# Attention and expert kernel on eight cores: even-parity key columns copied on chip, the fixed key columns loaded first, the query fill shared by two engines

## The chip, the cores and the metric

One Trainium2 chip; the kernel runs on all 8 of its cores, each on its own eighth of the sequences, with no exchange between them. The metric is the device time of the slowest core in microseconds (us).

## What is computed

`x` holds 32 sequences of 256 rows of 128 numbers. The output is x + attention(LN(x)) + experts(LN(x)), where LN is a layer norm without weights.

```python
q, k, v = xn @ Wq.T, xn @ Wk.T, xn @ Wv.T          # 16 heads of 8
k_pad, v_pad = concat([last_k, k]), concat([last_v, v])   # 63 fixed rows ahead
idx = arange(l)[:, None] + arange(64)[None, :]      # each query sees its last 64 keys
scores = einsum('blhd,blwhd->blwh', q, k_pad[:, idx]) * dh ** -0.5
out = einsum('blwh,blwhd->blhd', softmax(scores, axis=2), v_pad[:, idx]) @ Wo.T
...
# experts: sigmoid router, the best 4 of 8 groups, then the best 8 of 32 experts, weights
# divided by their sum and times 2.5; every expert is down(silu(gate(h)) * up(h)); one shared one
```

## The kernel before

Each core has 4 sequences, that is 1024 rows, in two blocks (b = 0, 1) of 512 columns or 2 sequences (s = 0, 1). The expert work is a row of 34 units: n = 2j + b is expert pair j (16 pairs and the shared one) of block b. A unit is `gate(n)` and `up(n)` on TensorE (each three 128x512 products, L575 to L577: high and low parts of the numbers), a silu on ScalarE (L956), a product on VectorE (`hidden_up`, L1186), a weighting on VectorE (`hidden_weighted`, L1196), a split into a high part on ScalarE (L964) and a low part on GpSimd (L505), and `down(n)` on TensorE. All engines go through the units in the same order, and each engine runs its own list strictly in that order. Between the units stands the attention work. The tables at L66 to L134 say at which unit: `V_AT` the value products, `MAX_FROM = {8: 0, 19: 1}` the score maxima of block 0 from unit 8 on and of block 1 from unit 19 on, two groups k (of 16) a unit, and `ATT_AT = {18: 0, 33: 1}` the attention itself (scores, exp, weighted values), in the middle of the two units 18 and 33.

The scores need the queries and keys in a stacked layout. Queries and keys are split into three bf16 parts (QP and KP: ScalarE L883 and L889, VectorE L1090, GpSimd L500), stored to memory by SyncE (`store_parts`, L399) in 6 copies a head row, and loaded back as 48 partitions (6 parts times 8 numbers of a head) by 16 heads by columns: `load_stacks` (L413 to L423) into QS (queries, L418) and KS (keys). KS has two parities, because a window of 64 queries looks at 128 keys that begin at a multiple of 64 and TensorE takes blocks of 128: parity 1 holds the columns of the sequence as they are (L422, 1024 bytes in a run for block 0), parity 0 holds them shifted by 64 (L420, one load for each sequence, 384 bytes in a run), and its first 64 columns are the fixed keys (`load_key_init`, L429, 128 bytes in a run). Row 48 on of both hold constants: QS is filled with a part of the identity by ScalarE (`fill_queries`, L936, two halves), KS with the band mask by VectorE (`fill_keys`, L1044, four quarters).

SyncE's list is, in this order: the inputs; the parts of the fixed keys (L456); `store_parts(0)`; the wait for these stores, for the query fill and for the key fill; `load_stacks(0, 0, SEQ)`; `load_key_init()`; `store_parts(1)`; the residual loads (L468); then, inside unit 18, for each sequence a move of three rows (L475) and `load_stacks(1, s, s + 1)`, as soon as the scores of block 0 have read what lies there.

```python
    MAX_FROM = {8: 0, 19: 1}
    ATT_AT = {18: 0, 33: 1}
                if k == 0 or b > 0 and k % (NT * NG // SEQ) == 0:
                    pe.wait_ge(s_stk[b][s], 16 * NSTK[b])
                    pe.wait_ge(s_kis, 16 * SEQ)
```

TensorE's `max_scores` (L629) waits there for the stacks, VectorE's `maxima` (L1161) reduces the result. VectorE's routing is six functions, `route_groups` to `route_parts` (L1102 to L1159), called one after each of the units 0 to 5 (L1253, L1266). After unit 7 VectorE makes the third-part inputs of block 1 (`front_rest`, L1269). After the units 18 and 33 it divides the attention by its sums in three pieces (`normalise`, L1198).

Of the kernel before, what the change touches and what calls it, by code (L numbers as in the profile page):

```python
# [9 lines left out]
def attention_and_experts(nc: bass.Bass, x, x_t, w_front, k_init_t, v_init, gate_bias, w_experts, out):  # L10
# [9 lines left out]
    P = PART  # L20
    NBLK, _, TB = x_t.shape
    NT = TB // P
# [96 lines left out]
    MAX_FROM = {8: 0, 19: 1}  # L119
    MAX_STEP = 2  # L120
# [16 lines left out]
    with ctx:  # L137
# [108 lines left out]
        s_qfill = sem("query_stack_filled")  # L246
        s_kmask = sem("key_mask_stored")
# [50 lines left out]
        NSTK = (2 + SEQ, 3 + 1)  # L298
# [92 lines left out]
        def _(sp):  # L391
# [21 lines left out]
            def load_stacks(b, s0, s1):  # L413

                own = slice(s0 * L, s1 * L)
                sem = s_stk[b][s0]
                keys = stacked(k_dram[b])
                sp.dma_start(QS[0:M_ROW, :, own], stacked(q_dram[b])[:, :, own]).then_inc(sem, 16)  # L418
                for s in range(s0, s1):
                    sp.dma_start(KS[0:M_ROW, 0, :, s, WIN:L],  # L420
                                 keys[:, :, s * L:(s + 1) * L - WIN]).then_inc(sem, 16)
                sp.dma_start(KS[0:M_ROW, 1, :, s0:s1, :].rearrange("p h s r -> p h (s r)"),  # L422
                             keys[:, :, own]).then_inc(sem, 16)  # L423
# [34 lines left out]

            sp.wait_ge(s_pst[0], 16 * NPST)
            sp.wait_ge(s_qfill, 2)  # L460
            sp.wait_ge(s_kmask, KEY_FILLS)
            load_stacks(0, 0, SEQ)
            load_key_init()
# [20 lines left out]
        def _(pool):  # L484
# [42 lines left out]
            pool.memset(V[:, 0:NU // 2, :], 0.0).then_inc(s_vz, 1)  # L527
# [10 lines left out]
            pool.memset(V[:, NU // 2:NU, :], 0.0).then_inc(s_vz, 1)  # L538
# [20 lines left out]
        def _(pe):  # L559
# [69 lines left out]
            def max_scores(b, k):  # L629
# [4 lines left out]
                if k == 0 or b > 0 and k % (NT * NG // SEQ) == 0:  # L634

                    pe.wait_ge(s_stk[b][s], 16 * NSTK[b])
                    pe.wait_ge(s_kis, 16 * SEQ)
# [199 lines left out]
        def _(act):  # L837
# [140 lines left out]
            fill_queries(H // 2, H)  # L978
# [49 lines left out]
        def _(dve):  # L1028
# [8 lines left out]

            def fill_keys(quarter):

                if quarter == 0:  # L1040
# [5 lines left out]
                              .broadcast_to([P, heads * SEQ, L])).then_inc(s_kmask, 1)  # L1046

# [173 lines left out]
            def finish(b):  # L1221
# [11 lines left out]
                            AX.XY, ALU.max)  # L1233
            front_variance(0)
# [18 lines left out]
            routing = (route_groups, route_top_groups, route_group_mask, route_experts, route_weights, route_parts)  # L1253
            for n in range(UNITS):
# [16 lines left out]
                if n in ATT_AT:  # L1271
                    for piece in range(NP):
                        normalise(ATT_AT[n], piece)
            for b in range(NBLK):
                finish(b)
# [45 lines left out]
```

## Time and profile before

| | us |
|---|---|
| median of 3 runs | 172.7 (172.39 to 172.71) |
| the profiled execution, its time | 171.77 |
| the same, span of its slowest core (core 0) | 170.0 |
| span of the other cores | 167.6 to 168.9 |
| TensorE busy | 140.5 (83%) |
| VectorE busy | 113.1 (67%) |
| ScalarE busy | 95.4 (56%) |
| GpSimd busy | 75.8 (45%) |

The profile is of one execution on its slowest core. Times in its rows count from the span's start. PE is TensorE's matmuls, PEld its weight loads, DVE VectorE, ACT ScalarE, POOL GpSimd, SPq the queue of SyncE that issues transfers. A name such as L642 is a line of the kernel, and "out<-in" are the program's names for what is written and read. "Idle before, releaser" is how long the engine stood still and what ended it.

### The profile page before, as it was taken

What the parts mean: (1) busy time and instruction counts of PE and PEld (TensorE: products, weight loads), DVE (VectorE), ACT (ScalarE), POOL (GpSimd) and SP (SyncE); (2) the same over time, 40 slices, a digit from 0 to 9 for tenths busy, and PEclk for the clock granted to TensorE, in tenths of its full rate; (3) what the DMA queues carried; (4) which work ended last, traced back from release to release, by engine and by line L of the source; (5) the groups of instructions that cost most, each with busy time, mean ns of one, the idle gap of its engine ahead of it and who ended that gap; (6) DMA issues with size and microseconds to landing.
All of it is one profiled execution on the core that took longest, in us unless ns stands there. A gap on an engine that the chain in (4) does not pass through costs nothing.

```text
span 170.0 us, 3824 instructions; the slowest of 8 cores (167.6 to 170.0 us)
## 1 busy us (share of the span) xinstructions
PE 140.5 (83%) x1490; PEld 101.5 (60%) x1490; DVE 113.1 (67%) x264; ACT 95.4 (56%) x172; POOL 75.8 (45%) x78
## 2 busy tenths in 40 slices
PE   6949889670099999897999339999999999989981
PEld 6838657340076676565657236766767777657750
DVE  2957899990049978946448904976788356644993
ACT  8997886454015553469748901233355556968830
POOL 7737670405005458358654600073345074466630
PEclk9978999998559999999999965999999999999997
DMA  7713769999986011012009999130010000000003
GB/s 159 198 36 89 247 181 140 110 127 147 262 247 182 0 20 74 0 23 87 4 6 141 119 129 120 13 96 0 2 50 0 7 5 0 4 4 2 4 4 123
DMA packets 16512, 13.44 MB, mean 79 GB/s; under 512 B 6511, under 2 KB 14574, under 8 KB 16494
## 3 DMA queue, kind: packets, MB, share of 16 engines
q1 hardware_dynamic: 15486, 10.64, 36.8%
q10 hardware_dynamic: 1008, 2.56, 5.7%
q8 instruction: 12, 0.20, 0.5%
q14 instruction: 6, 0.05, 0.1%
HBM read 9.27 MB, written 3.77 MB: 77 GB/s over the span
## 4 chain that ended last, share of the span: by engine, by line
PE 53%; DVE 12%; ACT 10%; DMA 9%; issue 6%; SPq 6%; POOL 2%; DVEq 0%; ACTq 0%
DMA KS<-ki_dram 8%; PE pR L575 7%; PE pR L576 7%; PE pR L577 7%; PE pO L575 5%; PE pF L642 5%; PE pR L756 4%; PE pC L679 4%; ACT QS L936 4%; PE pO L577 3%; PE pO L576 3%; DVE HID L1196 3%; SPq L429 2%; DVE RD L1218 2%; PE pF L733 2%
## 5 line engine op out<-in xcount | busy, mean ns | idle before, releaser
L505 POOL TENSOR_TENSOR HL<-HID,HH 128x512 fp32r<-128x512 f32 x34 | 43.7, 1285 | 55.9 <-ACT HH L964 55.9
L956 ACT ACTIVATE SG<-pR 128x512 f32<-128x512 f32 x34 | 20.2, 596 | 54.2 <-PE pR L577 54.1
L575 PE MATMUL pR<-xh,gu_hi 128*128 128x512 f32 x68 | 32.8, 483 | 3.5 <-DVE HID L1186 2.9
L1186 DVE TENSOR_TENSOR HID<-pR,SG 128x512 f32<-128x512 f32 x34 | 23.4, 690 | 15.6 <-PE pR L577 7.9
L1165 DVE TENSOR_REDUCE NM<-pF 128x4 f32<-128x512 f32 x32 | 20.5, 683 | 11.7 <-PE pF L642 11.7
L1196 DVE TENSOR_TENSOR HID<-HID,pC 128x512 f32<-128x512 f32 x32 | 21.8, 681 | 9.8 <-PE pC L679 9.8
L576 PE MATMUL pR<-xl,gu_hi 128*128 128x512 f32 x68 | 27.6, 406 | 0.0
L577 PE MATMUL pR<-xh,gu_lo 128*128 128x512 f32 x68 | 27.5, 404 | 0.0
L964 ACT ACTIVATE HH<-HID 128x512 fp32r<-128x512 f32 x34 | 21.5, 633 | 1.2
L972 ACT ACTIVATE PT<-pF 128x512 f32<-128x512 f32 x32 | 17.4, 596 | 7.4 <-PE pF L733 7.4
L489 POOL TENSOR_TENSOR gu_lo<-w_raw,gu_hi 128x512 fp32r<-128x512 f32 (+1 forms) x9 | 11.0, 1222 | 20.8 <-ACT gu_hi L854 20.8
L642 PE MATMUL pF<-KS,QS 128*64 128x128 bf16 x256 | 11.3, 237 | 8.6 <-DMA KS<-ki_dram 8.6
L575 PEld LDWEIGHTS pR<-xh,gu_hi 128*128 128x128 f32 x68 | 13.4, 197 | 8.1 <-issue 4.5
L642 PEld LDWEIGHTS pF<-KS,QS 128*64 128x64 bf16 x256 | 8.6, 120 | 14.8 <-issue 14.8
L575 PE MATMUL pO<-HH,d_hi 128*128 128x512 f32 x34 | 16.3, 479 | 0.0
L756 PE MATMUL pR<-PT,V 128*32 128x64 f32 x512 | 11.3, 233 | 5.3 <-issue 5.3
L577 PEld LDWEIGHTS pR<-xh,gu_lo 128*128 128x128 f32 x68 | 13.2, 194 | 3.2
L576 PEld LDWEIGHTS pR<-xl,gu_hi 128*128 128x128 f32 x68 | 13.3, 196 | 2.0
L679 PE MATMUL pC<-CTP,SEL 96*128 96x512 bf16 x32 | 12.5, 390 | 2.1 <-DVE HID L1196 2.1
L577 PE MATMUL pO<-HH,d_lo 128*128 128x512 f32 x34 | 13.7, 402 | 0.0
L576 PE MATMUL pO<-HL,d_hi 128*128 128x512 f32 x34 | 13.6, 401 | 0.0
L756 PEld LDWEIGHTS pR<-PT,V 128*32 128x32 f32 x512 | 8.6, 117 | 7.9 <-issue 7.5
(138 smaller groups left out, 207.1 us busy)
## 6 DMA issues: line engine op xcount, KB each, us to landing
w_raw<-w_experts ACTq DMA_DIRECT2D x6, 384.0 KB, 3.4
KS<-k_dram SPq DMA_DIRECT2D x4, 288.0 KB, 13.1
k_dram<-KP SPq DMA_DIRECT2D x4, 256.0 KB, 3.6
w_raw<-w_experts SPq DMA_DIRECT2D x2, 384.0 KB, 6.7
q_dram<-QP SPq DMA_DIRECT2D x2, 384.0 KB, 6.6
QS<-q_dram SPq DMA_DIRECT2D x1, 768.0 KB, 9.8
KS<-k_dram SPq DMA_DIRECT2D x1, 768.0 KB, 19.3
QS<-q_dram SPq DMA_DIRECT2D x2, 384.0 KB
```

Of the source, the lines that this page charges most:

```text
L505: pool.tensor_tensor(HL[:, n % HH_SLOTS, :], HID[:, n % HID_SLOTS, :], HH[:, n % HH_SLOTS, :].bitcast(f32), ALU.subtract).then_inc(s_hl, 1)
L575: nc.tensor.matmul(dst, hi, m_hi, start=start, stop=False)
L576: nc.tensor.matmul(dst, hi, m_lo, start=False, stop=False)
L577: return nc.tensor.matmul(dst, lo, m_hi, start=False, stop=stop)
L642: last = nc.tensor.matmul(dst[half * WIN:(half + 1) * WIN, i * P:(i + 1) * P], QS[:, h, q0:q0 + WIN], KS[:, half, h, s, c * P:(c + 1) * P] ...
L679: nc.tensor.matmul(pC[:, :], SEL[:, j * P:(j + 1) * P], CTP[:, b * TB:(b + 1) * TB], start=True, stop=True).then_inc(s_cb, 1)
L756: last = nc.tensor.matmul(dst[32 * g:32 * g + 32, cols], V[:, u, v0:v0 + HG * DH], p, start=i % 2 == 0, stop=i % 2 == 1)
L956: nc.scalar.activation(silu_at(n), gate_bank(n)[:, :], ACT.Silu).then_inc(s_sg, 1)
L964: nc.scalar.activation(HH[:, n % HH_SLOTS, :], HID[:, n % HID_SLOTS, :], copy).then_inc(s_hh, 1)
L1165: v.tensor_reduce(NM[:, t, hg * HG:(hg + 1) * HG], front("max", b, k)[:, :].rearrange("p (h r) -> p h r", h=HG), AX.X, ALU.max, negate=Tru ...
L1186: v.tensor_tensor(HID[:, n % HID_SLOTS, :], up_bank(n)[:, :], silu_at(n), ALU.mult).then_inc(s_h1, 1)
L1196: v.tensor_tensor(h, h, pC[:, :], ALU.mult).then_inc(s_hid, 1)
```

## The change

It has four parts. (1) `load_stacks` no longer loads parity 0 of the keys; VectorE copies it from parity 1 (`copy_keys`, 48 partitions by 16 heads by 192 columns in bf16, one copy for each sequence of each block): both copies of block 0 at the end of VectorE's unit 7, those of block 1 at the end of the units 18 and 20. TensorE waits for them in `max_scores`. (2) `load_key_init` stands ahead of `load_stacks` in SyncE's list, and ahead of the wait for the stores. (3) The second half of the query fill goes from ScalarE to VectorE. (4) `route_groups` is called ahead of unit 0, so every later routing function comes one unit earlier; GpSimd's two clearings of V are split 3 to 5 instead of 4 to 4.

```diff
--- before.py
+++ after.py
@@ -117,6 +117,7 @@
     V_AT = {3: (0, 0), 4: (0, 1), 27: (1, 0), 28: (1, 1)}
     ROWS_AT = {8: [("c", 0)], 16: [("m", 0)], 28: [("m", 1)]}
     MAX_FROM = {8: 0, 19: 1}
+    KEYS_AT = {7: [(0, 0), (0, 1)], 18: [(1, 0)], 20: [(1, 1)]}
     MAX_STEP = 2
     MAX_AT = {n + i: (b, MAX_STEP * i, MAX_STEP * (i + 1))
               for n, b in MAX_FROM.items() for i in range(NT * NG // MAX_STEP)}
@@ -244,6 +245,7 @@
         s_const = sem("pool_constants")
         s_identb = sem("identity_bf16_done")
         s_qfill = sem("query_stack_filled")
+        s_keven = sem("even_key_columns_copied")
         s_kmask = sem("key_mask_stored")
         s_kiz = sem("key_init_cleared")
         s_qkh = sem("qk_weights_high")
@@ -295,7 +297,7 @@
         s_os = sem("out_stored")
         s_dve = sem("dve_chain")
 
-        NSTK = (2 + SEQ, 3 + 1)
+        NSTK = (2, 3)
         KEY_FILLS = 4
         NPST = sum(len(rows) for rows in Q_ROWS + K_ROWS)
         HALF = HG * DH // 2
@@ -416,9 +418,6 @@
                 sem = s_stk[b][s0]
                 keys = stacked(k_dram[b])
                 sp.dma_start(QS[0:M_ROW, :, own], stacked(q_dram[b])[:, :, own]).then_inc(sem, 16)
-                for s in range(s0, s1):
-                    sp.dma_start(KS[0:M_ROW, 0, :, s, WIN:L],
-                                 keys[:, :, s * L:(s + 1) * L - WIN]).then_inc(sem, 16)
                 sp.dma_start(KS[0:M_ROW, 1, :, s0:s1, :].rearrange("p h s r -> p h (s r)"),
                              keys[:, :, own]).then_inc(sem, 16)
 
@@ -456,11 +455,11 @@
                 store_rows(ki_dram, kip, a, K_ROWS[a], s_kid)
             store_parts(0)
 
+            sp.wait_ge(s_kmask, KEY_FILLS)
+            load_key_init()
+            sp.wait_ge(s_qfill, 2)
             sp.wait_ge(s_pst[0], 16 * NPST)
-            sp.wait_ge(s_qfill, 2)
-            sp.wait_ge(s_kmask, KEY_FILLS)
             load_stacks(0, 0, SEQ)
-            load_key_init()
             store_parts(1)
 
             sp.wait_ge(*filled("x", NBLK - 1))
@@ -524,7 +523,7 @@
             pool.wait_ge(s_mask, 3)
             pool.memset(maskb[32:MASK_ROW, :], 1.0).then_inc(s_mask, 2)
             pool.wait_ge(s_mask, 5)
-            pool.memset(V[:, 0:NU // 2, :], 0.0).then_inc(s_vz, 1)
+            pool.memset(V[:, 0:3, :], 0.0).then_inc(s_vz, 1)
             pool.wait_ge(s_const, 1)
             front_rstd(0)
             front_rstd(1)
@@ -535,7 +534,7 @@
             weights_low(1)
             front_part3(0, 0)
             front_part3(0, 1)
-            pool.memset(V[:, NU // 2:NU, :], 0.0).then_inc(s_vz, 1)
+            pool.memset(V[:, 3:NU, :], 0.0).then_inc(s_vz, 1)
             pool.wait_ge(s_vz, 2)
             for i in range(HG):
                 d0 = (i * DH + HALF) % (2 * HALF)
@@ -631,10 +630,12 @@
                 dst = fill("max", b, k)
                 t, hg = divmod(k, NG)
                 s, c = divmod(t, L // P)
-                if k == 0 or b > 0 and k % (NT * NG // SEQ) == 0:
-
-                    pe.wait_ge(s_stk[b][s], 16 * NSTK[b])
+                if k % (NT * NG // SEQ) == 0:
+                    if b > 0 or s == 0:
+                        pe.wait_ge(s_stk[b][s], 16 * NSTK[b])
                     pe.wait_ge(s_kis, 16 * SEQ)
+
+                    pe.wait_ge(s_keven, SEQ * b + s + 1)
                 for i in range(HG):
                     h = hg * HG + i
                     for half in range(2):
@@ -975,7 +976,6 @@
             act.wait_ge(s_kiz, 1)
             nc.scalar.activation(first[:, :], ki[:, 0:1], ACT.Sigmoid)
             fill_queries(0, H // 2)
-            fill_queries(H // 2, H)
             act.wait_ge(s_wf, 16)
             nc.scalar.activation(qk_hi[:, :], WF[:, 0:2 * P], copy).then_inc(s_qkh, 1)
             front_norm(1)
@@ -1035,6 +1035,13 @@
                 ins.then_inc(s_dve, 1)
                 dve.wait_ge(s_dve, chain["k"])
 
+            def fill_queries(h0, h1):
+
+                dve.wait_ge(s_identb, 1)
+                v.tensor_copy(QS[:, h0:h1, :].rearrange("p h (c q) -> p (h c) q", q=WIN),
+                              identb[:, MASK_ROW:P].rearrange("p (a q) -> p a q", a=1)
+                              .broadcast_to([P, (h1 - h0) * NT * 2, WIN])).then_inc(s_qfill, 1)
+
             def fill_keys(quarter):
 
                 if quarter == 0:
@@ -1044,6 +1051,11 @@
                 v.tensor_copy(KS[:, odd, h0:h0 + heads, :, :].rearrange("p h s r -> p (h s) r"),
                               maskb[:, :].rearrange("p (a r) -> p a r", a=1)
                               .broadcast_to([P, heads * SEQ, L])).then_inc(s_kmask, 1)
+
+            def copy_keys(b, s):
+
+                dve.wait_ge(s_stk[b][s if b > 0 else 0], 16 * NSTK[b])
+                v.tensor_copy(KS[0:M_ROW, 0, :, s, WIN:L], KS[0:M_ROW, 1, :, s, 0:L - WIN]).then_inc(s_keven, 1)
 
             def front_variance(b):
                 tiles = range(b * NT, (b + 1) * NT)
@@ -1231,6 +1243,7 @@
             v.tensor_copy(identb[:, :], ident[:, :]).then_inc(s_identb, 1)
             v.tensor_reduce(upper[:, :], ident[:, :].rearrange("p (g y) -> p g y", y=2 * HALF)[:, :, HALF:2 * HALF],
                             AX.XY, ALU.max)
+            fill_queries(H // 2, H)
             front_variance(0)
             front_variance(1)
             front_norm(0)
@@ -1250,7 +1263,8 @@
             fill_keys(2)
             fill_keys(3)
             route_scores()
-            routing = (route_groups, route_top_groups, route_group_mask, route_experts, route_weights, route_parts)
+            route_groups()
+            routing = (route_top_groups, route_group_mask, route_experts, route_weights, route_parts)
             for n in range(UNITS):
                 for use in beside[n]:
                     if use[0] == "max":
@@ -1271,6 +1285,9 @@
                 if n in ATT_AT:
                     for piece in range(NP):
                         normalise(ATT_AT[n], piece)
+                if n in KEYS_AT:
+                    for b, s in KEYS_AT[n]:
+                        copy_keys(b, s)
             for b in range(NBLK):
                 finish(b)
 
```

## Rows read from the trace of the kernel before

**Rows 1.** The page: granted clock of the span, in 40 slices of 4.25 us

```profile
PEclk9978999998559999999999965999999999999997
```

**Rows 2.** Timeline, VectorE at the end of unit 7, TensorE's first score group: start us, us, what

```profile
37.62 0.68 DVE L1090 SCALAR_TENSOR_TENSOR QKF<-pO,KP 128x512 f32<-128x512 f32 x1
...
46.60 1.06 PE L642 MATMUL pF<-KS,QS 128*64 128x128 bf16 x16 [8.57 <-DMA KS<-ki_dram]
```

**Rows 3.** Timeline of SyncE's queue, which issues the transfers

```profile
21.51 0.32 SPq L399 DMA_DIRECT2D k_dram<-KP  x1
23.66 0.33 SPq L418 DMA_DIRECT2D QS<-q_dram  x1
24.03 2.08 SPq L420 DMA_DIRECT2D KS<-k_dram  x2
...
29.46 6.40 SPq L429 DMA_DIRECT2D KS<-ki_dram  x2
```

**Rows 4.** Transfers of 32 to 34, 44 to 46 and 96 to 98 us: queue, packets, MB, share

```profile
q1 hardware_dynamic: 603, 0.23, 137.6%
...
q1 hardware_dynamic: 1123, 0.50, 123.3%
...
q8 instruction: 1, 0.02, 5.6%
```

**Rows 5.** Windows of 1 us: PE, PEld, DVE, ACT, POOL busy; granted clock, DMA share, GB/s

```profile
23.00:24.00 1.00, 0.47 (x3) 0.04 (x1) 0.97 (x5) 1.00 (x2) 0.94 (x4) 1.00 0.12 39
...
41.00:42.00 1.00, 0.00 (x0) 0.00 (x0) 0.00 (x0) 0.00 (x0) 0.07 (x1) 0.64 0.97 142
...
51.00:52.00 1.00, 1.00 (x13) 0.76 (x10) 0.86 (x2) 0.98 (x3) 0.24 (x1) 0.74 0.95 313
...
99.00:100.00 1.00, 0.00 (x0) 0.00 (x0) 0.00 (x0) 0.00 (x0) 0.00 (x0) 0.65 1.19 138
...
106.00:107.00 1.00, 1.00 (x15) 0.84 (x12) 0.96 (x3) 0.21 (x1) 0.00 (x0) 0.94 0.56 65
```

**Rows 6.** Timeline around the end of unit 18, VectorE and TensorE

```profile
100.33 1.08 PE L756 MATMUL pR<-PT,V 128*32 128x64 f32 x32 [5.25 <-issue]
104.07 0.29 DVE L1213 COPY RD<-pR 128x128 f32<-128x128 f32 x1 [6.10 <-PE pR L756]
...
105.50 0.91 PE L642 MATMUL pF<-KS,QS 128*64 128x128 bf16 x16
...
106.66 1.28 DVE L1165 TENSOR_REDUCE NM<-pF 128x4 f32<-128x512 f32 x2
```

**Rows 7.** Timeline of the start, all engines; in brackets the idle time and its releaser

```profile
2.15 7.11 ACT L936 ACTIVATE QS<-ident 128x4096 bf16<-128x4096 f32 x2
3.37 1.91 POOL L527 MEMSET V<- 128x2176 f32 x1
3.62 0.87 DVE L1053 BATCH_NORM_STATS2 stats<-X 128x6 f32<-128x128 f32 x4 [1.76 <-DMA X<-x]
5.45 2.22 POOL L495 TENSOR_TENSOR rstd<-veps,half_neg 128x4 f32<-128x4 f32 x2 [0.17 <-DVE veps L1059]
7.70 0.16 DVE L1074 SCALAR_TENSOR_TENSOR shift<-mv,rstd 128x4 f32<-128x4 f32 x1
9.47 1.63 ACT L862 ACTIVATE X<-X,shift,rstd 128x128 f32<-128x128 f32 x4
```

**Rows 8.** Groups of VectorE's instructions by shape: busy us, mean ns, idle before

```profile
L1186 DVE TENSOR_TENSOR HID<-pR,SG 128x512 f32<-128x512 f32 x34 | 23.4, 690 | 15.6 <-PE pR L577 7.9 <-issue 6.6 <-DVE SB_ L1099 0.6
...
L1044 DVE COPY KS<-maskb 128x4096 bf16<-128x4096 bf16 x4 | 4.7, 1219 | 0.0
```

**Rows 9.** Timeline of GpSimd: the same subtraction beside VectorE's fill and without it

```profile
9.64 1.08 POOL L533 TENSOR_TENSOR qk_lo<-WF,qk_hi 128x256 fp32r<-128x256 f32 x1 [1.97 <-ACT qk_hi L980]
...
13.41 0.73 POOL L489 TENSOR_TENSOR d_lo<-w_raw,d_hi 128x256 fp32r<-128x256 f32 x1
```

**Rows 10.** Weight loads from ScalarE's queue (L843), us from issue to landing

```profile
DMA to landing us min/median/max: 2.6/3.2/15.0
```

## The prediction

> **What bounds the kernel now.** I read the 40-slice rows first. TensorE is busy 83% of the span, and its granted clock has two lows after the start, at slices 11 and 12 (42 to 51 us) and 24 and 25 (98 to 106 us) [rows 1]. So I looked for what stood ahead of each. In the timeline TensorE does nothing for 8.57 us until 46.60 us and then begins the first score group, released by a load of fixed keys [rows 2]; it came there at 38.0, and VectorE was done at 38.3. This wait ends in SyncE's queue: the last store of parts is issued at 21.51, the stack loads begin at 23.66 (queries, then the two parity-0 loads, then parity 1), and the fixed keys come behind them all, at 29.46 [rows 3]. All these bytes land one after the other until 46.5 [rows 3, 4]. The second hole is other: TensorE stands still for 5.25 us until 100.33, put down to "issue", that is to nothing the profile shows [rows 6]. One packet of the instruction queue falls in 96 to 98 us, in the middle of the stack loads of block 1 [rows 4]; I read the hole as TensorE out of instructions, the fetch being behind these loads. What follows each hole is slow too: the clock falls to its lower level, 1.2 GHz, about 3.3 us after work stopped (0.64 in the window 41 to 42, so at 41.3) and about 4.2 us after it stopped the other time (0.65 in 99 to 100), and is back at 2.4 GHz only at 51.5 (0.74 in its window) and 106.1 (0.94) [rows 5]. Elsewhere TensorE is the engine that sets the pace.
>
> **The start (part 3).** ScalarE fills the queries until 9.26, and only then normalises block 1, at 9.47, though the shift that this needs was there at 7.86 [rows 7]. With one fill of 3.6 us less it waits for the shift instead: 1.6 us earlier, of which I take 1.5, as ScalarE is without a gap from there to the parts of block 0. VectorE's half is like the key fill, 4096 columns in bf16, 1.22 us [rows 8]. It goes into the 1.76 us in which VectorE waits for x [rows 7], so it costs nothing; without that cover 1.2. SyncE's whole chain moves with it: the last store at 20.0, its landing at 22.15. GpSimd's fill of V begins at 3.37 for 1.91 us and shrinks by a quarter, 0.5 us; its power of the variance waits only for VectorE at 5.45 [rows 7]. The part of it moved to the second clearing stands where GpSimd had nothing due, so nothing.
> GpSimd's subtraction of 128x256 took 1.08 us beside VectorE's fill and 0.73 alone [rows 9]: a bf16 copy of VectorE holds GpSimd up. Here the new fill (1.9 to 3.1) lies beside GpSimd's mask steps, which the shorter clearing makes good by 0.5 of at most 1.2; I take no loss, with 0.6 as bound. The Trainium skill, "SBUF — State Buffer", section "Who interferes with whom", says that such a copy takes the shared port pair for the whole instruction and the other engine fully blocks; by that the start would lose the full 0.6 of the bound.
>
> **The loads of block 0 (parts 1, 2).** In 32 to 34 us, in which mainly parity-0 loads ran, the queue moved 0.23 MB, 0.115 MB a us [rows 4]. The two loads are 2 x 288 KB = 0.59 MB: 5.1 us less (bounds 3.5 and 6). The fixed keys are 2 x 768 = 1536 packets; at the 1123 packets in 2 us of 44 to 46 [rows 4] that is 2.7 us. They no longer follow the stacks but fall into the gap between the last store and the first stack load, where the engines are nearly idle (share 0.12 in 23 to 24) [rows 5]; the gap has room for 1.5, so 1.2 remain ahead of the stacks. Landing: 46.5 - 1.5 - 5.1 - 2.7 + 1.2 = 38.4. SyncE's issues: two loads fewer, which is 2.08 us of its time [rows 3]; the two of the fixed keys are issued before the landing of the stores that it waits for anyway, and `store_parts(1)` comes out earlier behind them, with nobody waiting.
> **The copies.** 48x3072 in bf16. The nearest row is the fill, 4096 elements of the same two types in 1.22 us [rows 8], so 0.91 each. The far bound is the rate of a product of 512 floats in 0.69 us [rows 8], 4.1 us each. I take 0.91. First copy 38.4 to 39.3, so TensorE begins at 39.4 in place of 46.6: -7.2, the 1.5 of the start in it. VectorE stands at this wait ahead of its maxima, but TensorE has nothing to give it then, as it waits for the same loads. The second copy delays the first maxima by some 0.3. Part 4 reorders the routing; VectorE's sum up to unit 7 stays, so nothing (bounds -0.5 and +0.5).
> **The clock after it.** TensorE would come to the wait at about 36.8 and stand for 2.6 us, less than the 3.3 after which it fell [rows 2, 5]. From 46.6 to 51.5 it ran at half clock; half of 4.9 is 2.4, and I take 2.0, as VectorE has its own work there: -2.0.
> **The hole at 95 us.** Of the loads behind which the fetch stands the parity-0 one, 288 KB or 0.29 MB, goes: 2.6 us at the rate above. I take -2.2 (bounds 0 and the whole 5.25). Then 3.0 remain, less than either time after which the clock fell, and the half clock from 100.33 to 106.1 goes as well: half of 5.8, taken as -2.7.
> **The end of unit 18.** The new wait that costs: the copy stands behind the third piece of the division. VectorE has this piece from 104.07 to 106.7 and then the maxima at 106.66; TensorE had begun their scores at 105.50 [rows 6]. Now VectorE copies to 107.6, and only then TensorE may begin the scores, and all in its list behind them, the output projection and `up(19)` too, comes later: 0.91 of copy and about 1.1 for what was done beside the division: +2.0 (bounds 0.9 and 5.2, with a slow copy). The copy at unit 20 lies in a stretch paced by TensorE: +0.3 (0 to 4.1).
>
> Sum: -7.2 + 0.3 - 2.0 - 2.2 - 2.7 + 2.0 + 0.3 = -11.5. The profiled execution took 171.77, so 160.3; the median of 172.7 stands 0.9 above it, which gives **161.2 us**.
>
> **Rivals.**
> (A) The forecast, 161.2, its own range 157.5 to 163.5. Chance 0.5.
> (B) The hole at 95 us stays as it is, because the fetch waits for the turn of its queue and not for the bytes ahead of it. Then 4.9 are missing: 166.1. A weight load took 15.0 us to land in the worst case and 3.2 in the middle one [rows 10], which speaks for a delay that grows with the bytes queued; that there is but one packet to see speaks for neither. Chance 0.28. The Trainium skill, "DMA: Bandwidth & Descriptors", section "Queues, rings and completion order", says that an engine goes round its queues packet by packet; by that neither the fetch nor the weights would wait for the stacks to drain, and the loads that go would shorten nothing there, which is this case.
> (C) The loads of block 0 gain less, landing at 40.5, as all eight cores read the memory at once. TensorE then stands for 4.7 us, the clock falls as before: 161.2 + 2.1 + 2.0 = 165.3, and with (B) 170.2. For it: the rate of these loads varied (0.23 and 0.50 MB in 2 us [rows 4]). Chance 0.14.
> (D) The loads removed don't set the landing; parity 1 lands as late as it did, less the 1.5 of the start. The first stage gives 0.6, no clock is won there, unit 18 costs 2.3: 172.7 - 0.6 + 2.3 = 174.4 if the hole stays, 169.5 if not. Against it: the transfers ran without a gap. Chance 0.03.
> (E) Slower: the copy runs at the slow rate, 4.1 us. Each us of copy beyond 0.91 counts four times: twice at unit 7, where both stand ahead of the maxima, and once each at units 18 and 20. 3.2 x 4 = 12.8, and the clock of the first stage is not won: 161.2 + 12.8 + 2.0 = 176.0. It decides from about 3.3 us a copy, (11.5 - 2.0) / 4 + 0.91. Against it: types and runs are like those of the fill; for it: the fill reads one row again and again, the copy reads 48 rows of its own. Chance 0.05.
>
> **The numbers.** 0.2%, that is 0.35 us, is about what a measurement tells from no change. Faster: A, B, C and half of D, 0.94. Slower: E and half of D, 0.05; 0.01 for the same. The range takes in A with its bounds and B, and the milder form of C: 157.5 to 168.0, which leaves out (B) with (C), D, E, and unknown costs in B.
>
> **What would show it.** In the profile after: ScalarE's block-1 normalisation near 7.9; the first score group near 39.4, released by a VectorE copy of 0.9 us; no low clock in 40 to 50; the idle time ahead of the weighted values near 90 us down from 5.25 to about 3 with the clock at 1.0 after it; a new wait of TensorE for the copy of some 2 us at the end of unit 18. Wrong would be: a copy over 2 us, stacks landing after 41, or the hole unchanged.

## The result, and the profile after

The changed kernel takes 167.5 us (median of 4 runs, 166.6 to 168.5) against 172.5 in the runs beside them: a ratio of 0.971, interval 0.965 to 0.977. Forecast was 161.2, a gain of 11.5 us; 5.1 came. The profiled execution takes 166.63 us with a span of 164.8 on core 4, against 171.77 and 170.0.

The page of the changed kernel, its first row of part 1 and its clock row:

```profile
PE 139.2 (84%) x1490; PEld 99.5 (60%) x1490; DVE 120.4 (73%) x269; ACT 92.5 (56%) x171; POOL 77.9 (47%) x78
...
PEclk9999999999699999999999855999999999999999
```

The low clock of slices 11 and 12 [rows 1] has shrunk to one slice; that of 24 and 25 has not gone, it now takes the slices 23 to 25 and is longer. The waits of all engines of the changed kernel (us in total, times, longest):

```profile
PE pF L643 <- DVE KS L1058: 5.3, 2, 3.1
...
PE pF L734 <- issue: 1.6, 1, 1.6
```

TensorE no longer waits for a load of fixed keys (8.57 us [rows 2]) but for VectorE's copies, in two places: 3.1 us ahead of the first scores and 2.15 us at unit 19. Its hole without a visible releaser in unit 18 has fallen from 5.25 us [rows 6] to 1.56; in the median core it went from 5.0 to 1.9.

The timelines of all eight cores give the balance. Each entry is the median over the cores in the one profiled execution, in us from the span's start (TensorE's instructions, but for the end, which is VectorE's last):

| | before | after | forecast of the step | measured |
|---|---|---|---|---|
| first scores of block 0 | 45.8 | 41.2 | -7.2 | -4.6 |
| from there to the first attention scores (unit 18) | 29.7 | 29.5 | +0.3 - 2.0 | -0.2 |
| from there to the first scores of block 1 (unit 19) | 28.4 | 26.9 | -2.2 - 2.7 + 2.0 | -1.5 |
| from there to the last group of them | 21.4 | 23.1 | +0.3 | +1.7 |
| from there to the end | 40.2 | 40.6 | 0 | +0.4 |

The last column adds up to -4.2. The slowest core of each execution, which sets the time, went from 170.0 to 164.8.

The changed kernel's timelines follow, of its slowest core, core 4. The start (us of start and length, engine, line, what, idle time before):

```profile
1.92 1.46 POOL L518 TENSOR_SCALAR_AFFINE_SELECT maskb<-maskb 128x256 bf16<-128x256 bf16 x1
6.05 2.01 POOL L494 TENSOR_TENSOR rstd<-veps,half_neg 128x4 f32<-128x4 f32 x2 [0.17 <-DVE veps L1071]
8.02 0.79 POOL L532 TENSOR_TENSOR qk_lo<-WF,qk_hi 128x256 fp32r<-128x256 f32 x1
8.13 0.70 DVE L1086 SCALAR_TENSOR_TENSOR shift<-mv,rstd 128x4 f32<-128x4 f32 x1
8.87 0.88 ACT L863 ACTIVATE X<-X,shift,rstd 128x128 f32<-128x128 f32 x2 [2.16 <-DVE shift L1086]
```

ScalarE begins block 1 at 8.87, not 7.9. GpSimd's mask step took 1.46 us beside VectorE's fill, and its powers of the variance begin at 6.05, 0.6 late against [rows 7]: the bound of the prediction came true in full. The shift, 0.16 us before, now takes 0.70: GpSimd's subtraction (L532), which came at 9.64 before [rows 9], now lies beside it. The two together are most of the 1.0 us by which 8.87 misses 7.9. SyncE's queue between the last store and the stacks:

```profile
20.91 0.33 SPq L401 DMA_DIRECT2D k_dram<-KP  x1
21.36 1.03 SPq L428 DMA_DIRECT2D KS<-ki_dram  x2
23.64 0.30 SPq L420 DMA_DIRECT2D QS<-q_dram  x1
23.98 0.53 SPq L421 DMA_DIRECT2D KS<-k_dram  x1
```

The last store goes out 0.6 us sooner than in [rows 3], but the stack loads not at all (23.64, before 23.66; in the median core 24.0, before 23.7), with the two fixed-key loads between them. The last of the loads that TensorE needs, parity 1, lands at 40.3 (median core 39.4); before, the last of them, the fixed keys, landed at 46.5 (median core 45.7). So all has landed 6.2 us sooner, where 8.1 were forecast. VectorE, GpSimd and TensorE at the end of unit 7 and after it:

```profile
39.13 0.68 DVE L1102 SCALAR_TENSOR_TENSOR QKF<-pO,KP 128x512 f32<-128x512 f32 x1
39.96 1.15 POOL L499 TENSOR_TENSOR QP<-QKF,QP 128x512 bf16<-128x512 f32 x1 [4.80 <-ACT QP L890]
40.36 3.39 DVE L1058 COPY KS<-KS 48x3072 bf16<-48x3072 bf16 x2 [0.55 <-DMA KS<-k_dram]
41.07 1.87 POOL L499 TENSOR_TENSOR KP<-QKF,KP 128x512 bf16<-128x512 f32 x1
42.07 1.07 PE L643 MATMUL pF<-KS,QS 128*64 128x128 bf16 x16 [3.10 <-DVE KS L1058]
```

VectorE ends unit 7 at 39.8, not 36.8, waits half a us for the stacks and then makes two copies of 3.39 us together, beside GpSimd's part of the keys (1.87 us), and TensorE starts at 42.07. On five of the eight cores the first copy waits for the load as here and takes 1.25 us or more; on the three others it stands behind VectorE's work, begins at 39.2 to 39.8 and takes 0.94. The end of unit 18, with the hole ahead of 91.54:

```profile
91.54 0.10 PEld L734 LDWEIGHTS pF<-QS,KS 128*128 128x128 bf16 x1 [1.67 <-issue]
94.21 0.29 DVE L1225 COPY RD<-pR 128x128 f32<-128x128 f32 x1 [2.30 <-PE pR L757]
96.59 0.29 DVE L1231 TENSOR_TENSOR O<-O,RD 128x128 f32<-128x128 f32 x1
96.80 0.94 DVE L1058 COPY KS<-KS 48x3072 bf16<-48x3072 bf16 x1
97.89 1.06 PE L643 MATMUL pF<-KS,QS 128*64 128x128 bf16 x16 [2.15 <-DVE KS L1058]
```

The copy itself is as long as forecast, 0.94 us, and stands just where the prediction said, between the end of the division and the scores. What the prediction left out is the clock between the two stops. Windows (PE, PEld, DVE, ACT, POOL busy; granted clock, DMA share, GB/s):

```profile
42.00:54.00 12.00, 11.58 (x108) 8.32 (x109) 11.19 (x17) 4.55 (x9) 5.50 (x5) 0.86 0.57 153
...
93.00:94.00 1.00, 1.00 (x33) 0.77 (x32) 0.00 (x0) 1.00 (x1) 1.00 (x1) 0.65 0.20 41
97.00:98.00 1.00, 0.11 (x3) 0.14 (x5) 0.75 (x1) 0.00 (x0) 0.00 (x0) 0.50 1.22 118
103.00:104.00 1.00, 1.00 (x14) 0.39 (x15) 0.00 (x0) 0.25 (x1) 0.00 (x0) 0.73 0.00 0
```

TensorE worked again from 91.5, yet its clock fell to the lower level near 93.3; then came 2.15 us without work, and the clock was back only at 103.5. The low stretch is 10.2 us here, where before it was 6.8 [rows 5]. That is so on four of the eight cores; on the four others the clock fell only near 97, and the low stretch is 3.4 us. Before, it was 6.8 on six cores and 3.4 on two. Why a core takes the one course or the other is not shown. From the first attention scores to the last group of scores of block 1 the four cores with 10.2 us take 50.2 to 50.8 us, the four others 48.7 to 49.3, and the median core before took 50.1.

The first row shows another miss: in the 12 us after the first scores VectorE is busy 11.19. The same stretch of the kernel before:

```profile
46.60:58.60 12.00, 11.63 (x103) 8.24 (x105) 9.11 (x15) 4.13 (x8) 4.56 (x4) 0.80 0.55 156
```

### The profile page after: what moved, and what is told of

Its sections match the earlier page's. It is cut to its first block, busy times and chain, and to the rows that moved or that the text cites. A ratio compares the mean times of both kernels' runs of the same rounds, so it can differ in the third digit from the quotient of the medians.

```text
span 164.8 us, 3828 instructions; the slowest of 8 cores (162.8 to 164.8 us)
## 1 busy us (share of the span) xinstructions
PE 139.2 (84%) x1490; PEld 99.5 (60%) x1490; DVE 120.4 (73%) x269; ACT 92.5 (56%) x171; POOL 77.9 (47%) x78
## 4 chain that ended last, share of the span: by engine, by line
PE 51%; DVE 19%; DMA 13%; issue 6%; ACT 5%; POOL 4%; SPq 0%; DVEq 0%; ACTq 0%; POOLq 0%
DMA KS<-k_dram 10%; PE pR L574 7%; PE pR L575 6%; PE pR L576 6%; PE pO L574 5%; PE pF L643 5%; PE pC L680 4%; PE pR L757 4%; DVE HID L1208 4%; PE pO L576 3%; PE pO L575 3%; DVE RD L1230 3%; PE pF L734 2%; DVE NM L1177 2%; DMA X<-x 2%
## 5 line engine op out<-in xcount | busy, mean ns | idle before, releaser
L574 PE MATMUL pR<-xh,gu_hi 128*128 128x512 f32 x68 | 33.6, 494 | 6.0 <-DVE HID L1198 5.3
L1198 DVE TENSOR_TENSOR HID<-pR,SG 128x512 f32<-128x512 f32 x34 | 23.4, 689 | 15.7 <-PE pR L576 8.2
L734 PEld LDWEIGHTS pF<-QS,KS 128*128 128x128 bf16 x256 | 9.0, 98 | 6.6 <-issue 4.2
L734 PE MATMUL pF<-QS,KS 128*128 128x64 bf16 x256 | 10.7, 193 | 2.5 <-issue 1.6
## 6 DMA issues: line engine op xcount, KB each, us to landing
QS<-q_dram SPq DMA_DIRECT2D x1, 768.0 KB, 10.2
KS<-k_dram SPq DMA_DIRECT2D x1, 768.0 KB, 16.4
```

The costliest lines, as they stand in the source:

```text
L574: nc.tensor.matmul(dst, hi, m_hi, start=start, stop=False)
L734: last = nc.tensor.matmul(dst[:, i * WIN:(i + 1) * WIN], KS[:, w % 2, h, s, (w // 2) * P:(w // 2 + 1) * P], QS[:, h, q0:q0 + WIN], start=T ...
L1198: v.tensor_tensor(HID[:, n % HID_SLOTS, :], up_bank(n)[:, :], silu_at(n), ALU.mult).then_inc(s_h1, 1)
```

## Experiments

Ratios are to the kernel before, timed in the same rounds; an interval stands in brackets. A difference of two of them is called one only where their intervals lie apart.

**The changed kernel once more**, beside the second set of parts: 0.974 [0.966, 0.982]. With 0.971 above, this is what the parts are read against. By the words of the expectation, 0.974 would make gains of the fixed keys last (0.968) and of the loads in block 1 (0.972); with these intervals neither is one.

> The changed kernel as it is, so that the single parts can be read against it on one chip. Every theory: a ratio to the kernel before of 0.967 to 0.976. If it came out at 0.968 or less, the runs with the fixed keys last and with loads in block 1 show no gain over it; if at 0.974 or more, both do.

**Query fill on ScalarE again.**

```diff
 # scalar
             fill_queries(0, H // 2)
+            fill_queries(H // 2, H)
 # vector
-            fill_queries(H // 2, H)
             front_variance(0)
```

> Both halves of the query fill on ScalarE again, the rest as in the changed kernel. Theory P (the fill on VectorE holds GpSimd up at the start and so gives back 0.6 of the 1.5 us that ScalarE gains; the other part is lost between the last store and the stack loads, because the fixed-key loads lie there): GpSimd's mask step takes 0.41 us again instead of 1.46, the shift of block 1 comes near 7.7, ScalarE's block-1 normalisation near 9.5, the last store near 21.5, and the stack loads are issued about 0.5 us later than in the changed kernel; the time is 0.3 to 0.8 us longer than the changed one's 167.5, about 168. Rival Q (the sharing is worth what was forecast and the loss lies wholly elsewhere): 1.5 us longer, 169.0. Rival R (the sharing is worth nothing, as the stack loads started at 23.64 in both profiles): 167.5.

0.979 [0.976, 0.983], median 168.5. The intervals overlap; by the middle values the sharing gives about 1 us. In the trace GpSimd's mask step takes 0.41 us again and ScalarE begins block 1 at 9.47, as P says, but the stack loads are issued at 24.1 in the median core, where the changed kernel has 24.0, and the first scores come at 41.4 in place of 41.2. So the gain of the start does not show at the place where it was to be taken, and where the 1 us comes from, if it is one, stays open: P, Q and R are not told apart.

**The fill behind the shift.**

```diff
-            fill_queries(H // 2, H)
             front_variance(0)
...
             front_shift(1)
+            fill_queries(H // 2, H)
             fill_keys(0)
```

> VectorE's half of the query fill stands behind the shift of block 1 instead of at the start, where it ran beside GpSimd's mask steps. Theory P (at the start it makes GpSimd's mask step take 1.46 us instead of 0.41 and the powers of the variance 0.6 us late): the powers come at 5.1 to 5.4, the shift at 7.4 to 7.8, but 1.2 us more stand between the shift and the subtractions at 11, so these are 0.5 us late; time within 0.5 us of the changed kernel's 167.1. Rival Q (the start of the shift sets all behind it): 0.6 us or more faster. Rival R (the fill holds GpSimd's subtraction of the query weights): slower by 0.5 us or more.

Timeline of that kernel's start:

```profile
1.92 0.41 POOL L518 TENSOR_SCALAR_AFFINE_SELECT maskb<-maskb 128x256 bf16<-128x256 bf16 x1
5.43 1.02 POOL L494 TENSOR_TENSOR rstd<-veps,half_neg 128x4 f32<-128x4 f32 x1 [0.61 <-DVE veps L1071]
8.43 1.21 DVE L1041 COPY QS<-identb 128x4096 bf16<-128x4096 bf16 x1
11.84 1.28 DVE L1092 TENSOR_TENSOR xl<-pF,xh 128x512 fp32r<-128x512 f32 x2
```

GpSimd's step is back at 0.41 us and the powers begin at 5.43: VectorE's fill was what held them up. But the fill now stands ahead of VectorE's subtraction, which comes at 11.84, later than the 11.03 of the changed kernel. 0.972 [0.968, 0.975]: no gain to be seen, as P said.

**Fixed keys last.**

```diff
-            sp.wait_ge(s_kmask, KEY_FILLS)
-            load_key_init()
-            sp.wait_ge(s_qfill, 2)
             sp.wait_ge(s_pst[0], 16 * NPST)
+            sp.wait_ge(s_qfill, 2)
+            sp.wait_ge(s_kmask, KEY_FILLS)
             load_stacks(0, 0, SEQ)
+            load_key_init()
```

> SyncE's order of before (waits, stacks, then fixed keys), the rest as in the changed kernel. Theory P (the fixed-key loads fill a gap, but delay the landing of the last stores by 0.6 us): the stack loads are issued near 23.1 instead of 23.64; all has landed about 1.5 to 2.2 us later than the 40.3 of the changed kernel, near 42; the time is near 169. Rival Q (the fixed keys cost the queue 2.7 us wherever they stand): landing unchanged at 40.3, time 167.5. Rival R (they cost the stack loads more ahead than behind): landing near 39.5, time below 167.

SyncE's queue, and the time from issue to landing of the parity-1 load:

```profile
23.14 0.33 SPq L420 DMA_DIRECT2D QS<-q_dram  x1
23.51 1.55 SPq L421 DMA_DIRECT2D KS<-k_dram  x1
25.11 3.14 SPq L428 DMA_DIRECT2D KS<-ki_dram  x2
```

```profile
DMA to landing us min/median/max: 14.4/14.4/14.4
```

The stacks are issued 0.5 us sooner and parity 1 lands at 23.5 + 14.4 = 37.9, where in the changed kernel it lands at 24.0 + 16.4 = 40.3. In the median core it is 37.9 against 39.4, but here the fixed keys, which TensorE needs too, land behind it, at 39.0. The ratio is 0.968 [0.964, 0.972], not slower than the changed kernel. P is wrong and R is nearer: the fixed-key loads ahead delay the stacks by nearly as much as they save behind them. The 1.5 us which the prediction took for them are not there.

**Parity 0 of block 0 loaded again**, block 1 still copied.

```diff
-    KEYS_AT = {7: [(0, 0), (0, 1)], 18: [(1, 0)], 20: [(1, 1)]}
+    KEYS_AT = {18: [(1, 0)], 20: [(1, 1)]}
...
+                if b == 0:
+                    for s in range(s0, s1):
+                        sp.dma_start(KS[0:M_ROW, 0, :, s, WIN:L],
+                                     keys[:, :, s * L:(s + 1) * L - WIN]).then_inc(sem, 16)
```

> Parity 0 of block 0 is loaded as before (the fixed keys stand first and the fill is shared as in the changed kernel), only block 1 is copied. Theory P (nearly all of the gain is the landing of block 0's stacks, 6.2 us sooner, of which 4.0 to 4.6 reach TensorE, since the copies take the rest): the first score group waits till 45 to 46 us, the time is 171 to 172, a ratio of 0.99 to 1.0. Rival Q (the shared fill and block 1 bring a share of their own): 169 to 170.

0.999 [0.993, 1.004], as P said, and the old wait is back on TensorE, here put down to "issue":

```profile
PE pF L648 <- issue: 8.6, 1, 8.6
```

So all that the change gains is gained here, by two loads that are not made.

**Parity 0 of block 1 loaded again**, block 0 copied (the same edit with b > 0).

> Parity 0 of block 1 is loaded again as before, with no copies at units 18 and 20; block 0 is copied. Theory P (in block 1 the change takes 3.7 us off TensorE's hole ahead of unit 19 but pays for it with a wait of 2.15 us for the copy and a clock low for 10.2 us instead of 6.8 on core 4; net 1 to 2 us won, 0 on some cores): the hole is 4.4 to 5.3 us again, no wait of TensorE for a copy at unit 19, the time 168.0 to 169.5. Rival Q (all of the gain of block 1 holds): 170. Rival R (the copies of block 1 cost more than they give): 166.5 or less.

0.972 [0.965, 0.978]. TensorE's waits in it:

```profile
PE pF L738 <- issue: 5.2, 1, 5.2
PE pF L647 <- DVE KS L1062: 4.7, 1, 4.7
```

The hole of unit 18 is 5.2 us again (4.0 to 5.2 over the cores, 1.6 to 2.2 in the changed kernel), and the time is that of the changed kernel: what the shorter hole gives, the copies take back. P's 168.0 to 169.5 and R's 166.5 both miss the measured 167.5. That the hole goes from 5.2 to 1.6 and back with one load of 288 KB for each sequence shows what it hangs on; that TensorE is out of instructions there, and by which way the loads delay them, is not shown.

**The copy ahead of the third piece of the division.**

```diff
                     for piece in range(NP):
+                        if n in KEYS_AT and piece == NP - 1:
+                            copy_keys(*KEYS_AT[n][0])
                         normalise(ATT_AT[n], piece)
-                if n in KEYS_AT:
+                if n in KEYS_AT and n not in ATT_AT:
```

> The copy of sequence 0 of block 1 stands ahead of the third piece of the division of unit 18, where VectorE stood still for 2.3 us from 91.9, instead of behind it. Theory P (the copy behind the division is what TensorE waits for, 2.15 us, and this wait keeps the clock low): the wait is gone or under 0.5 us, the low clock ends 3 us sooner on the cores where it lasted 10 us, the time is 164.0 to 165.5. Rival Q (VectorE sets the pace there all the same, as its sum is unchanged): only 0.9 us or less is won, 166.6 or more. Rival R (the stack loads have not landed by then and VectorE waits, which delays the third piece): slower, over 168.

```profile
91.72 0.95 DVE L1058 COPY KS<-KS 48x3072 bf16<-48x3072 bf16 x1
95.68 0.29 DVE L1225 COPY RD<-pR 128x128 f32<-128x128 f32 x1 [3.02 <-PE pR L757]
96.82 0.64 PE L643 MATMUL pF<-KS,QS 128*64 128x128 bf16 x16
```

That is the timeline of its unit 18: the copy fills VectorE's idle time, the third piece is not delayed, and TensorE's scores of block 1 no longer wait for it. The clock that fell at 93 is up again in the window 98 to 99:

```profile
95.00:96.00 1.00, 1.00 (x25) 0.83 (x18) 0.32 (x2) 0.11 (x1) 0.00 (x0) 0.50 0.76 200
98.00:99.00 1.00, 1.00 (x6) 0.65 (x5) 0.97 (x4) 0.00 (x0) 0.00 (x0) 1.00 1.25 133
```

0.949 [0.945, 0.954], median 163.2: one copy of 0.94 us moved ahead of seven short instructions is worth 4 us. P holds, with somewhat more than it said. How the 4 us divide can be read from the cores. From the first attention scores to the last group of scores of block 1, the cores with a low stretch of 3.4 us take 46.2 to 46.8 us here (five cores) and 48.7 to 49.3 in the changed kernel: some 2.5 us are won at an equal clock, that is by the wait and what hung on it. The rest is the clock: its low stretch is 3.4 us or none here, and was 10.2 on half of the cores.

**Three edits together**: this one, the fixed keys last, and GpSimd's first clearing of V behind its powers.

```diff
             pool.wait_ge(s_const, 1)
             front_rstd(0)
             front_rstd(1)
+            pool.memset(V[:, 0:3, :], 0.0).then_inc(s_vz, 1)
```

> Three edits on the changed kernel: the unit-18 copy ahead of the third piece, the fixed keys behind the stacks again, and GpSimd's first clearing of V behind its powers of the variance. Theory P: the first is worth 4 us as measured; the clearing moved gives back the 0.6 us by which the powers were late (6.05 to 5.45), the order of the fixed keys 0 to 0.6: 162.0 to 163.0, a ratio of 0.940 to 0.948. Rival Q (the start is not what sets the stacks' landing, and the order does nothing): the ratio 0.949 of the one edit. Rival R (the edits get in each other's way, the fixed keys land last and TensorE waits for them): over 0.95.

0.951 [0.941, 0.961]: no gain of the other two shows, though GpSimd's powers begin at 5.19 in place of 6.05. The clearing now lies beside VectorE's key fill, of which two took 4.04 us in place of 2.35.

**GpSimd's parts of block 1 wait for the copies.**

```diff
                 if n == PARTS_AT + 1:
+                    pool.wait_ge(s_keven, SEQ)
                     front_part3(1, 0)
```

> GpSimd waits for both copies of block 0 before it makes the third parts of block 1, which ran beside these copies (its key part took 1.87 us instead of 1.15 there, and the two copies 2.8 to 3.4 us together instead of 2 x 0.94). Theory P (VectorE and GpSimd hold each other up, and that is what makes the copies long): the two copies take 1.9 us together, TensorE begins the score maxima 0.4 to 0.8 us sooner, the time falls by 0.5 to 1.5 us, to 0.96 to 0.966 of before. Rival Q (the copies are long because the transfers run into the same memory): 2.8 us or more still, time unchanged. Rival R (the copies get short, but the stores of block 1 come later and nothing is won): copies 1.9, time within 0.3 us.

```profile
40.85 1.82 DVE L1059 COPY KS<-KS 48x3072 bf16<-48x3072 bf16 x2 [1.53 <-DMA KS<-k_dram]
42.76 1.17 POOL L499 TENSOR_TENSOR QP<-QKF,QP 128x512 bf16<-128x512 f32 x1 [5.97 <-DVE KS L1059]
```

With GpSimd silent until 42.76 the two copies take 1.82 us, not 3.39: the length of the copies is GpSimd's doing. The Trainium skill, "SBUF — State Buffer", section "Who interferes with whom", states the rule that the two engines lock each other out for whole instructions. The trace agrees with it, by 1.82 against 3.39. The time is 0.976 [0.965, 0.987] all the same; R is nearest.

**Every copy twice.**

```diff
-                v.tensor_copy(KS[0:M_ROW, 0, :, s, WIN:L], ...).then_inc(s_keven, 1)
+                link(v.tensor_copy(KS[0:M_ROW, 0, :, s, WIN:L], ...))
+                v.tensor_copy(KS[0:M_ROW, 0, :, s, WIN:L], ...).then_inc(s_keven, 1)
```

> Every copy of the changed kernel is made twice, so 4 more copies, two at unit 7 and one each at units 18 and 20; each adds 0.94 to 1.9 us of VectorE. Theory P (a copy at unit 7 delays TensorE by half the pair only, and the units after it are paced by VectorE, so all of it counts; at unit 18 TensorE waits for it, at unit 20 little does): TensorE's first score group 1.2 to 1.9 us later, its wait at unit 19 near 3.3 us instead of 2.15, the time 3 to 5 us longer, 170 to 172. Rival Q (the prediction's price of four times the length of a copy): 3.8 us longer, 170.9. Rival R (VectorE has slack after unit 7, only the first copy counts): 1.5 to 2.5 us longer, under 170.

```profile
39.73 1.87 DVE L1058 COPY KS<-KS 48x3072 bf16<-48x3072 bf16 x1 [0.23 <-DMA KS<-k_dram]
41.63 1.79 DVE L1059 COPY KS<-KS 48x3072 bf16<-48x3072 bf16 x1
43.35 0.94 DVE L1058 COPY KS<-KS 48x3072 bf16<-48x3072 bf16 x1
44.33 0.95 DVE L1059 COPY KS<-KS 48x3072 bf16<-48x3072 bf16 x1
43.57 1.06 PE L643 MATMUL pF<-KS,QS 128*64 128x128 bf16 x16 [4.92 <-DVE KS L1059]
```

0.988 [0.984, 0.993], median 170.4: 3.3 us more than the 167.1 of the changed kernel, for four added copies, 0.95 us each but for the one of 1.79 beside GpSimd. The time is in the range of P and near that of Q. In the median core the first scores are 1.9 us later, the first attention scores 2.8 us later. But the 0.9 us between are not surely the second copy's: on seven of the eight cores the clock around the first scores is low for 6.8 us, where in the changed kernel it is low for 3.4 on seven, and the one core that keeps 3.4 takes 29.5 us for this stretch, like the cores of the changed kernel (29.3 to 29.7).

**Stacks of block 0 by sequence**, on the kernel with the early copy.

```diff
-            load_stacks(0, 0, SEQ)
+            for s in range(SEQ):
+                load_stacks(0, s, s + 1)
...
-    KEYS_AT = {7: [(0, 0), (0, 1)], ...
+    KEYS_AT = {7: [(0, 0)], 9: [(0, 1)], ...
```

> On the kernel with the early copy at unit 18 (163.2): the stacks of block 0 are loaded one sequence after the other, each with its own semaphore, the copy of sequence 0 stands at unit 7 and that of sequence 1 at unit 9. Theory P (the landing of the stacks at 40.3 is what TensorE waits for at unit 8, and half of the bytes are enough for it): sequence 0 lands near 33 to 34, the copy waits only for VectorE, at 39.5, TensorE begins the scores near 40.6 or sooner with a wait of 1 to 2 us, the maxima come 1.5 to 2 us sooner as there is one copy ahead of them; the time is 160.5 to 161.7. Rival Q (VectorE's work up to unit 7 ends at 39.8 anyway, so nothing but the second copy is moved): 162.3 or more. Rival R (runs of 512 bytes take the queue longer, sequence 1 lands after unit 12): slower than 163.2.

```profile
39.51 0.68 DVE L1102 SCALAR_TENSOR_TENSOR QKF<-pO,KP 128x512 f32<-128x512 f32 x1
40.11 0.94 DVE L1058 COPY KS<-KS 48x3072 bf16<-48x3072 bf16 x1
41.20 0.41 PE L643 MATMUL pF<-KS,QS 128*64 128x128 bf16 x8 [1.85 <-DVE KS L1058]
```

The copy now begins as soon as VectorE's work of unit 7 is over, at 40.11, so the load is no longer what is waited for; the scores begin at 41.2 on this core. In the median core they begin at 40.3, 0.6 us sooner than with the early copy alone. 0.945 [0.942, 0.948], no sure difference from 0.949. Q holds: behind the loads stands VectorE, later than the prediction had it.

**The routing back in its old place**, on that kernel.

```diff
-            route_groups()
-            routing = (route_top_groups, route_group_mask, ...
+            routing = (route_groups, route_top_groups, route_group_mask, ...
```

> On the kernel with the stacks by sequence (162.98): route_groups is called after unit 0 again, and each later routing function one unit later, as in the kernel before. Theory P (the reorder makes VectorE and TensorE late up to unit 7: the first product of unit 0 came at 22.3 instead of 21.4 on core 4, TensorE stood for 2.4 us behind it, and VectorE ended unit 7 at 39.8 instead of 38.9, in spite of the earlier start): the first product near 20.8, VectorE's end of unit 7 near 38.4, TensorE's first scores 1.0 to 1.5 us sooner, near 39.2, the time 161.5 to 162.2. Rival Q (VectorE's sum up to unit 7 is the same in either order, so is its end): unchanged within 0.4 us, 162.6 to 163.3. Rival R (the routing is then the last thing of unit 5 and TensorE waits for its parts): slower by 0.5 or more.

VectorE's timeline near its first product (L1198), in the changed kernel and then in this one:

```profile
19.90 1.14 DVE L1116 TENSOR_TENSOR pmax<-SB_ 128x128 f32<-128x128 f32 x1
22.32 0.69 DVE L1198 TENSOR_TENSOR HID<-pR,SG 128x512 f32<-128x512 f32 x1
```

```profile
21.30 0.28 DVE L1116 TENSOR_TENSOR pmax<-SB_ 128x128 f32<-128x128 f32 x1
20.70 0.69 DVE L1198 TENSOR_TENSOR HID<-pR,SG 128x512 f32<-128x512 f32 x1 [0.81 <-DVE SB_ L1111]
```

The early `route_groups` (from L1116) stands ahead of the product for which TensorE waits: 22.32 against 20.70. VectorE's last product of unit 7 ends at 39.3 (median core) with it and at 37.6 without it, and the first scores come at 38.6 in place of 40.3. But the first attention scores come only 0.5 us sooner, and the ratio is the same 0.945 [0.942, 0.949].

**The first copy ahead of VectorE's two other products of unit 7**, on the last kernel.

```diff
                 if n == PARTS_AT:
+                    copy_keys(0, 0)
                     front_rest(1, 0)
                     front_rest(1, 1)
```

> The same, and the copy of sequence 0 at unit 7 stands ahead of VectorE's two products for the parts of block 1 (2 x 0.68 us), its stacks having landed by then. Theory P (VectorE's place in its list is what sets the first scores now): TensorE begins them 1.2 to 1.4 us sooner than in the run before, near 38 or at its own arrival, with a wait under 0.5 us; the clock does not fall near 42; the time is 1 to 2 us less than that of the run before. Rival Q (the units after 8 are paced by VectorE, whose sum is the same): under 0.4 us. Rival R (the stacks of sequence 0 land only near 38): the wait is for the transfer and the time is the same or longer.

0.945 [0.940, 0.950]. The first scores come at 38.2 in the median core, and again nothing of it is left at unit 18. Q holds. What binds between 38 and 70 us in these last kernels was not tried further.

## Why the forecast missed, by its steps

The direction, the place of the gain and both new waits of TensorE were forecast; its size was more than twice what came, and the time lies near the upper end of the range, where rivals B and C stood. None of the rivals is what happened in full. The hole did shrink, against B. Of C one half came: all had landed at 40.3 (C said 40.5), TensorE stood for 3.1 us and the clock fell. Its reason did not: the queue moved 119 to 151 GB/s between 26 and 38 us, no less than the 106 to 150 of the kernel before. Four steps failed.

*The start, -1.5, and the fixed keys, +1.2 - 2.7.* Neither reached the stacks. The 1.5 us were 0.6 at the last store, since VectorE's fill held GpSimd up, which the prediction had as a bound and did not take, and since the shift came to lie beside GpSimd's subtraction. The order of the fixed keys gains 0.4 us at the landing of the last load at most (39.0 against 39.4) and nothing in the time. Against that the two loads themselves were priced too low, at 5.1: with the fixed keys last, the kernel's old order, parity 1 lands at 37.9 in the median core and at 44.9 before, the fixed keys at 39.0 and at 45.7. Less the 0.6 of an earlier issue that is 6.1 to 6.4.

*VectorE at unit 7.* The prediction priced part 4 at nothing because VectorE's sum is the same. The order is not: TensorE waited for the first product, and VectorE ended unit 7 at 39.8 and not at 36.8 (median core 39.3, before 38.8). How much of that reaches the time is another matter: with the old order put back the first scores came 1.7 us sooner and the time was the same. Then the copies, priced from a fill that nothing stood beside, took 3.39 us in place of 1.82, and TensorE began at 42.07.

*The clock of the first stage, -2.0.* The prediction let TensorE stand for 2.6 us and the clock stay up. It stood for 3.1, and the clock fell just as it began again: 3.4 us of the scores' stretch were at the lower level, where before it was 4.9, so 1.5 us of low clock went and not all of it; 0.2 us came. What a full clock gives there, five cores show on which it did not fall (two in the second profile of the changed kernel, three with the early copy): 28.4 to 28.5 us from the first scores to the first attention scores, where the cores of the same kernels with about 3.4 us of low clock take 29.2 to 29.8 and the median core before took 29.6. So even a full clock was worth 1.1 and not 2.0. That VectorE, busy 11.19 of 12 us where it was 9.11, holds TensorE there for the rest is argued, not shown.

*The hole and the end of unit 18, -2.2 - 2.7 + 2.0 + 0.3.* The hole gave 3.7 and not 2.2 (3.1 in the median core). But the -2.7 for the clock did not come. The prediction took the hole and the wait for the copy as two prices to be added; they lie 4 us apart, and on four cores the clock was low through both, for 10.2 us, on the four others it fell at the second stop, for 3.4. And the wait itself was under-priced at +2.0: by the early copy it costs some 2.5 us at an equal clock, and with the clock 4. By the table the stretch from the first attention scores to the last group of block 1 misses its forecast by 2.8 us, the largest part of the miss together with the 2.6 of the first scores.

(E) counts each us of a longer copy four times. With the copies made twice, the four added ones took 1.79 and three times 0.95 us on the slowest core, 4.6 in sum, and the time grew by 3.3. So not every one counts in full.

One small slip in its chances: E and half of D make 0.065, and it gives 0.05 to slower and 0.01 to the same.

## What to carry to other kernels

When work is moved to an engine, look for the idle time in which it fits before looking at its price: the copy behind the division cost 4 us more than ahead of it. An order that leaves an engine's sum unchanged can still make another engine wait for the piece that moved back, though here the time did not show it. And two short stops of TensorE close together are not priced one by one: on half of the cores the clock was low for longer (10.2 us) than after the one long stop before (6.8).

## What the runs showed of the hardware

Where a bf16 copy on VectorE and an operation on GpSimd met, one or both took longer: GpSimd's mask step 0.41 to 1.46 us (VectorE's fill beside it stayed at 1.23), its part of the keys 1.15 to 1.87, a copy 0.94 to 1.90, two key fills 2.35 to 4.04. TensorE's clock fell on the slowest core with TensorE already at work again for 1.8 us after a stop of 1.56. From the first scores to the first attention scores, 3.4 us at the lower level cost about 1 us (28.5 against 29.2 to 29.8).
